# Score vectors as extra columns of the projections of two GAT layers, in halves of rows, with three banks in turn, on a four-layer graph network

## The chip, the cores and the metric

The kernel runs on the 8 cores of one Trainium2 chip. There are 16 graphs, and each core computes two of them whole ("graph 0" and "graph 1" below are the two of one core); the cores exchange nothing. The metric is device time in microseconds (us) of the slowest core, as the median of three runs.

## The reference, cut to what matters

A graph has N = 512 nodes with D = 128 features, and goes through four layers. Each adds its result to its input and normalizes the rows. The two layers that the change touches are the third and the fourth, called layer 2 and layer 3:

```python
x = _layernorm(x + _L0_gnn_ref(x, adj, ...))      # transformer, 8 heads
x = _layernorm(x + _L1_gnn_ref(x, L1_gnn_adj, adj, ...))  # 4 relations
x = _layernorm(x + _L2_gnn_ref(x, adj, L2_gnn_W, L2_gnn_a))
x = _layernorm(x + _L3_gnn_ref(x, adj, L3_gnn_W, L3_gnn_b, L3_gnn_a))

# layer 2
Wh = jnp.matmul(h, W)
s1 = jnp.einsum('bnf,f->bn', Wh, a1)
s2 = jnp.einsum('bnf,f->bn', Wh, a2)
e = jax.nn.leaky_relu(s1[:, :, None] + s2[:, None, :], negative_slope=ALPHA)
attn = jnp.where(adj > 0, e, NEG_INF)
attn = jax.nn.softmax(attn, axis=2)
h_prime = jnp.matmul(attn, Wh)
```

Layer 3 is the same with four heads of 32 features, and a bias on its projection. So both layers need, for each graph, a projection (512 x 128 by 128 x 128), one number for each node and head as a source of attention, one as its target, and then a 512 x 512 softmax per head (1 in layer 2, 4 in layer 3) times the projection.

## The kernel before, in words

A score tile is 128 rows by 512 columns of one head: 32 for each graph in layer 0, 4 in layer 2, 16 in layer 3. In layers 2 and 3 a tile goes through four engines. VectorE makes it (`mask`, L1336: target row plus mask of the edges), ScalarE applies the leaky ReLU with the source's number as bias (`prelu`, L1204) and the exponential (`exp`, L1147), TensorE transposes it in four pieces (`turn`, L869), VectorE or ScalarE copies it out of PSUM (`evac`, L1342 or L1152), and TensorE multiplies it by the projection (`sum2` L1054, `sum3` L882).

Ahead of the tiles of a layer stands a chain of small products. For layer 2: the rows y1 are transposed (`y1T`, L807) and copied (`y1T_out`, ScalarE, L1116, all 512 columns), a matmul makes the target row on all partitions (`targets`, L1015), four products with a vector give the source numbers (`s2`, L1032, copied by `s2_out`, L1469), and the projection follows (`wh`, L814, copied by `wh_out`, L1116). For layer 3: `y2T` (L807), `y2T_out` (L1116), `s3` (L1032: sources and targets of all heads, 8 columns), `s3_out` (VectorE, L1475 and L1476), four times `targets3` (four transposes of one target column spread over the partitions, L1025) and `targets_out` (ScalarE, L1214), and the projection `h3` (L814) with `h3_out` (VectorE, L1483). All products up to `h3` of one graph use one PSUM bank, one after another:

```python
gat_banks, sum_banks, target_banks = [gat, work[0]], [[acc, gat], [work[1], work[0]]], scores
```

At the end of layer 2, `pv2` (VectorE, L1488, L1491, L1376, L1378) divides a block of 128 rows, adds the residual and takes its statistics, GpSimd computes 1/sqrt (L766), and `block_norm` (L1384) writes the rows that `y2T` transposes. At the end of layer 3, `pv3`, `pv3T` (L1088) and `pv3_out` (L1499 to L1507) do the like.

The order of the work is set by `plan()`, a list scheduler that runs when the kernel is built: each step has a cost (`COSTS`), needs, and an urgency (the length of the way behind it, plus numbers of the table `URGENCY`, plus `HASTE` for graph 0), and steps whose possible starts fall in the same `SLACK` go by urgency. It gives each engine one list, and the engine runs through it in this order, waiting on semaphores. `plan` also chooses VectorE or ScalarE for an evacuation, and puts in matmuls on zeros (`warm_step`, L890) where TensorE would stand idle. In the core of the kernel the layers of the two graphs overlap: layer 0 of graph 1 with layer 1 of graph 0, the feed-forward of graph 1 (`up`, L965, `down`, L976) with layer 2 of graph 0, and layer 1 of graph 1 (`rel`, L996) with layer 3 of graph 0. Layers 2 and 3 of graph 1 come last.

## Time and profile before

| | |
|---|---|
| median of 3 runs | 221.09 us (220.8 to 221.57) |
| profiled execution | 220.83 us |
| span of its slowest core (7) | 219.0 us (cores: 214.6 to 219.0) |
| busy of the span: TensorE, VectorE, ScalarE, GpSimd | 91%, 82%, 75%, 21% |
| chain that ended last | TensorE 61%, VectorE 18%, ScalarE 8%, issue 8% |

The time of an execution holds 1.83 us that lie around the span. PE is TensorE's matmuls, PEld its weight loads, DVE VectorE, ACT ScalarE, POOL GpSimd, SP SyncE; L12 is line 12 of the kernel. A product of fp32 data shows two records for each matmul. A granted clock of 1.00 is TensorE's upper level of 2.4 GHz, and 0.50 the lower of 1.2 GHz; a number between them is a mean over a stretch that had both.

### The profile page before, as it was taken

The numbers are of one execution on the slowest core, as the hardware profiler recorded it, in microseconds if no ns is written. First come the engines' busy times: TensorE is split into PE (matmuls) and PEld (weight loads), VectorE is DVE, ScalarE is ACT, GpSimd is POOL, SyncE is SP. The second block draws the span as 40 slices with busy tenths as digits, with TensorE's granted clock in tenths as the row PEclk, the third lists the DMA queues.
The fourth block names the chain that finished last, engine by engine and source line by source line (L and its number), as shares of the span: only waits on it lengthen the run. The fifth ranks groups of instructions, "written<-read, shape, count | busy, mean of one in ns | idle before, by whom it ended". The sixth has DMA issues, their size and how long they took to land.

```text
span 219.0 us, 5434 instructions; the slowest of 8 cores (214.6 to 219.0 us)
## 1 busy us (share of the span) xinstructions
PE 199.1 (91%) x1879; PEld 146.0 (67%) x1879; DVE 179.3 (82%) x535; ACT 163.5 (75%) x329; POOL 45.3 (21%) x71
## 2 busy tenths in 40 slices
PE   6999899999999999999999988799999979867781
PEld 2436767778788788548978965357977938444570
DVE  7439899999999999924959989996989883599874
ACT  2459898999999869845729644999999611999770
POOL 8033019000403132100311434400220330001002
PEclk9999999999999999999999999999999995998878
DMA  4959983475694000000000000000000000000001
GB/s 111 182 141 133 142 234 111 92 149 140 179 123 69 3 0 4 1 3 0 0 3 0 4 1 0 0 3 1 3 4 12 12 0 27 0 0 6 0 12 36
DMA packets 8458, 10.64 MB, mean 49 GB/s; under 512 B 1296, under 2 KB 7184, under 8 KB 8432
## 3 DMA queue, kind: packets, MB, share of 16 engines
q1 hardware_dynamic: 5712, 7.02, 12.8%
q0 software_dynamic: 2432, 2.89, 9.8%
q10 hardware_dynamic: 288, 0.39, 0.5%
q8 instruction: 15, 0.25, 0.5%
q14 instruction: 11, 0.09, 0.1%
HBM read 10.30 MB, written 2.10 MB: 57 GB/s over the span
## 4 chain that ended last, share of the span: by engine, by line
PE 61%; DVE 18%; issue 8%; ACT 8%; DMA 2%; POOL 1%; DVEq 0%; POOLq 0%; ACTq 0%
PE tr_ps L869 16%; PE work_ps L996 10%; PE acc_ps L882 8%; DVE masked L1336 4%; PE work_ps L976 4%; PE scores_ps L913 4%; PE work_ps L965 3%; ACT probs L1147 2%; PE work_ps L882 2%; DVE probsT L1342 2%; DMA xT_s<-xT_in 2%; PE gat_ps L913 2%; PE work_ps L822 2%; PE work_ps L843 2%; ACT masked L1204 2%
## 5 line engine op out<-in xcount | busy, mean ns | idle before, releaser
L869 PE MATMUL tr_ps<-ident,probs 128*128 128x128 f32 x416 | 62.8, 281 | 7.1 <-ACT probs L1147 4.1
L869 PEld LDWEIGHTS tr_ps<-ident,probs 128*128 128x128 f32 x416 | 48.8, 144 | 18.5 <-ACT probs L1147 11.6
L1142 ACT ACTIVATE probs<-masked,negmax 128x512 f32<-128x512 f32 x64 | 44.7, 719 | 1.2 <-DVE negmax L1336 1.0
L1152 ACT ACTIVATE probsT<-tr_ps 128x512 f32<-128x512 f32 x70 | 40.2, 592 | 7.0 <-PE tr_ps L869 6.5
L1336 DVE CUSTOM_DVE_ANT_0 masked<-scores_ps,bias 128x512 f32<-128x512 f32 x51 | 34.4, 684 | 5.8 <-ACT probs L1142 4.5
L759 POOL TENSOR_TENSOR rstd<-mv,half_neg 128x2 f32<-128x2 f32 x16 | 13.6, 848 | 85.2 <-DVE mv L1370 85.2
L1147 ACT ACTIVATE probs<-masked 128x512 f32<-128x512 f32 x40 | 28.6, 719 | 0.4
L1204 ACT ACTIVATE masked<-masked,s_c 128x513 f32<-128x513 f32 x40 | 27.8, 718 | 0.5 <-DVE masked L1336 0.4
L1336 DVE CUSTOM_DVE_ANT_0 masked<-stack,adj_s 128x512 f32<-128x512 f32 x32 | 21.9, 688 | 6.6 <-ACT stack L1214 2.4
L1342 DVE COPY probsT<-tr_ps 128x512 f32<-128x512 f32 x34 | 23.2, 686 | 1.9 <-PE tr_ps L869 1.7
L996 PE MATMUL work_ps<-stack,y_parts 128*128 128x512 bf16 x96 | 22.5, 379 | 0.8 <-ACT y_parts L1186 0.8
L766 POOL TENSOR_TENSOR rstd<-mv,half_neg 128x1 f32<-128x1 f32 x16 | 9.3, 582 | 53.2 <-DVE mv L1378 53.2
L882 PE MATMUL acc_ps<-probsT,V 128*32 128x128 f32 x512 | 17.3, 276 | 0.0
L913 PE MATMUL scores_ps<-stack 128*128 128x512 bf16 x43 | 16.4, 381 | 0.2
L996 PEld LDWEIGHTS work_ps<-stack,y_parts 128*128 128x128 bf16 x96 | 9.1, 97 | 10.8 <-issue 1.6
L882 PEld LDWEIGHTS acc_ps<-probsT,V 128*32 128x32 f32 x512 | 13.0, 109 | 3.5 <-issue 3.5
L1336 DVE CUSTOM_DVE_ANT_0 masked<-gat_ps,bias 128x512 f32<-128x512 f32 x21 | 14.3, 682 | 0.9 <-ACT probs L1142 0.7
L890 PE MATMUL tr_ps<-warm_s 128*128 128x512 bf16 x37 | 12.5, 454 | 1.2 <-DVE warm_s L1254 1.2
L1214 ACT ACTIVATE stack<-scores_ps 128x512 f32<-128x512 f32 x8 | 4.7, 589 | 8.2 <-PE scores_ps L1025 8.2
L976 PE MATMUL work_ps<-rest_s,hT 128*128 128x128 f32 x64 | 8.7, 279 | 0.2 <-ACT hT L1177 0.2
L913 PE MATMUL gat_ps<-stack 128*128 128x512 bf16 x21 | 8.0, 382 | 0.8 <-DVE negmax L1336 0.8
L976 PEld LDWEIGHTS work_ps<-rest_s,hT 128*128 128x128 f32 x64 | 7.9, 191 | 1.2 <-issue 1.0
(171 smaller groups left out, 336.1 us busy)
## 6 DMA issues: line engine op xcount, KB each, us to landing
stack<-parts_d SPq DMA_DIRECT2D x42, 64.0 KB, 3.0
parts_d<-scratch SPq DMA_DIRECT2D x12, 128.0 KB, 2.1
adj_s<-adj_in POOLq DMA_DIRECT2D x2, 512.0 KB, 11.5
adjT_s<-adjT_in POOLq DMA_DIRECT2D x2, 512.0 KB, 9.8
rest_s<-rest_w_in SPq DMA_DIRECT2D x1, 896.0 KB, 6.1
more_s<-more_w_in SPq DMA_DIRECT2D x1, 578.0 KB, 12.3
x_s<-x_in SPq DMA_DIRECT2D x2, 256.0 KB, 11.4
out<-y SPq DMA_DIRECT2D x8, 64.0 KB, 1.6
```

The source lines that it names most:

```text
L759: nc.gpsimd.tensor_tensor(rstd[b][:, rows], mv[b][:, rows, 1], half_neg[:, rows], ALU.pow)\
L869: ins = nc.tensor.transpose(tr[t % 2][:, c * P:(c + 1) * P], probs[:, t % DEEP, c * P:(c + 1) * P], ident[:])
L882: ins = nc.tensor.matmul(into[32 * h:32 * h + 32, :], value(h), probsT[:, tiles[h] % TURNED_DEEP, q, :], start=(q == 0), stop=(q == C - 1) ...
L913: nc.tensor.matmul(scores0[t % len(scores0)][:], stack[b][:, 0, h, c * P:(c + 1) * P], stack[b][:, 1, h, :], start=True, stop=True).then_i ...
L976: ins = nc.tensor.matmul(ps[:, c * P:(c + 1) * P], left[:, f, c * P:(c + 1) * P], weights[:, f * P:(f + 1) * P], start=(f == 0 and c == ha ...
L996: ins = nc.tensor.matmul(ps[:], y0_parts[:, part, c, :], rel_masks[:, r, c, :], start=(part == c == 0), stop=(part == 2 and c == C - 1))
L1142: nc.scalar.activation(probs[:, t % DEEP, :], masked[:, t % DEEP, 0:N], ACT.Exp, bias=negmax[:, t:t + 1], scale=-1.0).then_inc(exp_done, 1)
L1147: nc.scalar.activation(probs[:, t % DEEP, :], masked[:, t % DEEP, 0:N], ACT.Exp, bias=masked[:, t % DEEP, N:N + 1], scale=-1.0, accum_out= ...
L1152: nc.scalar.activation(probsT[:, t % TURNED_DEEP], chunks(tr[t % 2]), ACT.Copy).then_inc(evac_act, 1)
L1204: nc.scalar.activation(masked[:, t % DEEP, 0:N + 1], masked[:, t % DEEP, 0:N + 1], ACT.Prelu, bias=s_c[b][:, c, n:n + 1], scale=ALPHA, alp ...
L1336: nc.vector.tensor_tensor_reduce(out=masked[:, t % DEEP, 0:N], in0=src, in1=bias[:, c, :], scale=scale, scalar=BIG, op0=ALU.add, op1=ALU.m ...
L1342: nc.vector.tensor_copy(probsT[:, t % TURNED_DEEP], chunks(tr[t % 2])).then_inc(evac_dve, 1)
```

## The change

- The score vectors (weights times attention vector, two columns for layer 2, eight for layer 3) are put beside the projection weights in SBUF by two small copies on GpSimd (a new step `augment`, after the weights are loaded and `prep` has made the vectors). `wh` becomes a product with 130 columns and `h3` one with 136, and `s2`, `s2_out`, `s3` and `s3_out` are gone.
- `targets` of layer 2 is now four transposes of the target column (a function `row_of`, which `targets3` uses too), after `wh_out`, not a matmul after `y1T_out`.
- `y1T`, `y1T_out`, `wh`, `wh_out`, `y2T`, `y2T_out`, `h3` and `h3_out` are done for each half of the rows (two blocks of 128). `wh_out` may be on VectorE or ScalarE, as `plan` chooses; it copies the two score columns first, then the projection. `h3_out` does the like.
- `y1T`, `wh`, `sum2`, `y2T`, `h3`, `targets3`, `sum3` and `pv3T` of both graphs take three banks in turn, in the order in which `plan` puts them; `targets` has a bank of its own.
- `COSTS` of the changed steps, the whole table `URGENCY` (its 240 or so numbers), `HASTE` (45 to 139) and `SLACK` (0.02 to 0.049) are others, so that the order of all engines moves. Among what moves: in layer 0, 4 evacuations go from ScalarE (51 to 47) to VectorE (13 to 17), and two steps `up_out` of graph 1 from VectorE to ScalarE.

The core of the diff:

```diff
-GAT = ["y1T", "s2", "wh", "y2T", "s3", "h3"]
...
         for half in range(HALVES):
-            step = add("y1T", b, half, halves[half], step)
-        y1T_out = add("y1T_out", b, 0, step)
-        targets = add("targets", b, 0, y1T_out)
-        scores = add("s2_out", b, 0, add("s2", b, 0, y1T_out))
-        wh = add("wh_out", b, 0, add("wh", b, 0, scores))
...
+            step = add("y2T_out", b, half, add("y2T", b, half, *y2[half * BLOCKS:(half + 1) * BLOCKS]))
+            scores.append(add("h3_out", b, half, add("h3", b, half, step)))
         for h in range(H3):
-            targets = add("targets_out", b, 1 + h, add("targets3", b, 1 + h, scores, targets, mask),
-                          ("rel", b, 3 * R - 1) if b else None)
+            add("targets_out", b, 1 + h, add("targets3", b, 1 + h, *scores), ("rel", b, 3 * R - 1) if b else None)
...
+LAST0 = ("mask", BATCH - 1, (0, *head_block(TILES0 - 1)))
+FIRST_FREE = [[None, None], [LAST0, LAST0, ("sums_out", BATCH - 1, SUMS0 // BLOCKS - 1)]]
...
-HASTE = 45
-SLACK = 0.02
+HASTE = 139
+SLACK = 0.049
...
-        gat_banks, sum_banks, target_banks = [gat, work[0]], [[acc, gat], [work[1], work[0]]], scores
+        gat_banks, row_bank = [gat, scores[0], acc], scores[1]
...
+            def augment_step(_b, _n):
+
+                pool.wait_ge(prep_ready, 1)
+                pool.wait_ge(rest_loaded, 16)
+                nc.gpsimd.tensor_copy(w["w2x"], wa_s[:, 0:2]).then_inc(augmented, 1)
+                nc.gpsimd.tensor_copy(w["w3x"], wa_s[:, 2:2 + 2 * H3]).then_inc(augmented, 1)
...
             def gat_begin(b, name):
-                n = GAT.index(name)
...
+                n = GAT.index((b, name))
+                bank = gat_banks[n % len(gat_banks)]
+                if n >= len(gat_banks):
+                    pe.wait_ge(gat_out[n % len(gat_banks)], n // len(gat_banks))
+                elif bank is acc:
+                    pe.wait_ge(acc_out, BATCH * HALVES * GROUPS)
+                else:
                     pe.wait_ge(masked_done, TILES0)
...
+            def scored(b, name, xt, half, weights):
+
+                pe.wait_ge(*gat_taken(b, f"{name[0]}{half}"))
+                pe.wait_ge(augmented, 2)
+                ps, n = gat_begin(b, f"{name[1]}{half}"), weights.shape[-1]
+                for k, c in enumerate(range(C)[chunks_of(half)]):
+                    ins = nc.tensor.matmul(ps[:, k * n:(k + 1) * n], xt[:, c * P:(c + 1) * P], weights, start=True, stop=True)
+                ins.then_inc(gat_done, 1)
...
+            def row_of(ps, columns):
+
+                for c in range(C):
+                    ins = nc.tensor.transpose(ps[:, c * P:(c + 1) * P], columns[:, c].broadcast_to([P, P]), ident[:])
+                return ins
 
             def targets_step(b, _n):
...
+                pe.wait_ge(ts2_ready[b], HALVES)
+                pe.wait_ge(masked_done, NUMBER[2, 0, 0, C - 1] + 1 if b else TILES0)
+                row_of(row_bank, ts2[b][:, :, 0:1]).then_inc(targets_done, 1)
...
-            def s2_step(b, _n):
-                source_scores(b, gat_begin(b, "s2"), y1T[b], slice(0, 1))
...
-            def s3_step(b, _n):
-                pe.wait_ge(*gat_taken(b, "y2T"))
-                source_scores(b, gat_begin(b, "s3"), y2T[b], slice(2, 2 + 2 * H3))
...
+            def wh_out_step(b, half):
+                ps, read = gat_take(b, f"wh{half}")
+                both, rows = ps[:, 0:BLOCKS * (P + 2)].rearrange("p (c k) -> p c k", c=BLOCKS), chunks_of(half)
+                nc.vector.tensor_copy(ts2[b][:, rows], both[:, :, P:]).then_inc(ts2_ready[b], 1)
+                nc.vector.tensor_copy(wh[b][:, rows], both[:, :, 0:P]).then_inc(read, 1)
```

What this does to the order of the instructions is shown at three places. Names are those of SBUF and PSUM buffers: `gat_ps`, `work_ps`, `acc_ps`, `scores_ps` and `tr_ps` are PSUM banks, `rest_s` and `more_s` hold weights, `gat_s`, `scratch` and `stack` are SBUF buffers used again for transposed rows, projections and target rows.

TensorE where layer 2 of graph 0 begins, beside the second half of graph 1's attention output (L937, `ctx`), before:

```order
L882 MATMUL acc_ps<-probsT,V 32x128 x16
L807 MATMUL gat_ps<-ident,y_0 128x128 x2
L807 MATMUL work_ps<-ident,x 128x128 x2
L937 MATMUL work_ps<-ident,ctx_s 128x128 x4
L1015 MATMUL scores_ps<-xT_s,wd_s 128x512
L1032 MATMUL gat_ps<-wa_s,xT_s 128x1 x4
L944 MATMUL work_ps<-ident,ctxn 128x128 x2
L965 MATMUL work_ps<-x1T,more_s 128x256 x2
L952 MATMUL work_ps<-more_s,ctxnT 128x128 x2
L814 MATMUL gat_ps<-rest_s,xT_s 128x128 x4
L976 MATMUL work_ps<-rest_s,hT 128x128 x4
```

The same place after the change (L828 transposes, L903 is the sum of layer 0, L986 `up`, L1037 the projection with its score columns, L958 `ctx`, L1046 `row_of`):

```order
L828 MATMUL work_ps<-ident,x 128x128 x2
L903 MATMUL acc_ps<-probsT,V 32x128 x16
L986 MATMUL work_ps<-x1T,more_s 128x256 x2
L1037 MATMUL acc_ps<-rest_s,xT_s 128x130 x2
L1037 MATMUL gat_ps<-rest_s,xT_s 128x130 x2
L958 MATMUL work_ps<-ident,ctx_s 128x128 x4
L986 MATMUL work_ps<-x1T,more_s 128x256 x2
L1046 MATMUL scores_ps<-ident,ts 128x128 x4
L965 MATMUL work_ps<-ident,ctxn 128x128 x2
L997 MATMUL work_ps<-rest_s,hT 128x128 x4
L973 MATMUL work_ps<-more_s,ctxnT 128x128 x2
```

The target row came third after the last `y_0` transpose and `ctx`; now the first `up` of graph 1 and both halves of `wh` stand ahead of `ctx`, and the target row comes after a second `up`.

TensorE where graph 1 passes from layer 2 to layer 3, before (L1088 is `pv3T` of graph 0, L1032 `s3`, L1025 `targets3`, L814 `h3`):

```order
L807 MATMUL work_ps<-ident,gat_s 128x128 x2
L890 MATMUL tr_ps<-warm_s 128x512 x3
L1088 MATMUL scores_ps<-ident,scratch 128x128
L807 MATMUL work_ps<-ident,gat_s 128x128 x2
L890 MATMUL tr_ps<-warm_s 128x512 x2
L1032 MATMUL work_ps<-wa_s,gat_s 128x8 x4
L1025 MATMUL scores_ps<-ident,t_c 128x128 x4
L814 MATMUL work_ps<-rest_s,gat_s 128x128 x4
L1025 MATMUL scores_ps<-ident,t_c 128x128 x4
L890 MATMUL tr_ps<-warm_s 128x512 x2
L1025 MATMUL scores_ps<-ident,t_c 128x128 x4
L890 MATMUL tr_ps<-warm_s 128x512 x2
```

After:

```order
L1065 MATMUL scores_ps<-gat_s,probsT 128x128 x4
L828 MATMUL acc_ps<-ident,gat_s 128x128 x2
L1037 MATMUL gat_ps<-rest_s,gat_s 128x136 x2
L911 MATMUL tr_ps<-warm_s 128x512 x4
L828 MATMUL scores_ps<-ident,gat_s 128x128 x2
L1037 MATMUL acc_ps<-rest_s,gat_s 128x136 x2
L911 MATMUL tr_ps<-warm_s 128x512 x2
L1046 MATMUL gat_ps<-ident,st 128x128 x4
L1046 MATMUL scores_ps<-ident,st 128x128 x4
L1046 MATMUL acc_ps<-ident,st 128x128 x4
L1046 MATMUL gat_ps<-ident,st 128x128 x4
L911 MATMUL tr_ps<-warm_s 128x512 x6
```

`s3` and the `pv3T` of graph 0 are gone from here, a half of `y2T` and of `h3` stands ahead of the other half, and the four target rows follow one another, into banks of their own.

VectorE at the same place, before (L1499 to L1378 behind it: a `pv3_out` of graph 0; L1475 and L1476: `s3_out`):

```order
L1499 RECIPROCAL rden_g<-den_g 128x4
L1502 TENSOR_TENSOR t_s<-scores_ps,rden_g 128x128
L1507 TENSOR_TENSOR t_s<-t_s,scratch 128x128
L1376 BN_STATS stats<-t_s 128x6
L1378 BN_AGGR mv<-stats 128x2
L1384 TENSOR_SCALAR y_0<-t_s,mv,rstd 128x128
L1475 COPY t_c<-work_ps 128x16
L1476 SCALAR_TENSOR_TENSOR s_c<-work_ps,c3s 128x4x4
L1384 TENSOR_SCALAR y_0<-t_s,mv,rstd 128x128
L1336 ISA masked<-stack,adj_s 128x512
L1336 ISA masked 128x1
L1483 TENSOR_TENSOR gat_s<-work_ps,rest_s 128x512
```

After, from the last `pv2` block of graph 1 (L1492) on:

```order
L1492 SCALAR_TENSOR_TENSOR t_s<-scores_ps,rden_g,y_1 128x128
L1381 BN_STATS stats<-t_s 128x6
L1383 BN_AGGR mv<-stats 128x2
L1481 TENSOR_TENSOR st<-gat_ps,c3s 128x16
L1483 TENSOR_TENSOR gat_s<-gat_ps,rest_s 128x256
L1389 TENSOR_SCALAR gat_s<-t_s,mv,rstd 128x128 x2
L1481 TENSOR_TENSOR st<-acc_ps,c3s 128x16
L1483 TENSOR_TENSOR gat_s<-acc_ps,rest_s 128x256
L1341 ISA masked<-stack,adj_s 128x512
L1341 ISA masked 128x1
```

The work for graph 0 that stood between the last block of layer 2 and the masks is gone from here, and `h3_out` comes ahead of the first mask (L1341).

## Rows read from the trace of the kernel before

**Rows 1.** The slowest core of the profiled execution: span and mean granted clock of TensorE.
```profile
core 7: 219.0 us, clock 0.966
```

**Rows 2.** Windows, core 7: stretch, length, then busy us and count: PE, PEld, DVE, ACT, POOL; clock.
```profile
30.00:90.00 60.00, 59.87 (x750) 46.87 (x749) 58.42 (x176) 55.02 (x105) 15.29 (x18) 1.00 0.42 89
...
110.00:139.00 29.00, 26.79 (x228) 21.77 (x220) 24.56 (x88) 16.81 (x36) 9.00 (x12) 1.00 0.01 2
...
140.00:165.00 25.00, 24.89 (x238) 17.49 (x236) 21.32 (x60) 24.62 (x57) 2.62 (x4) 1.00 0.01 3
...
180.00:185.00 5.00, 4.65 (x22) 4.56 (x23) 1.88 (x8) 0.60 (x1) 0.55 (x1) 0.51 0.11 30
...
190.00:212.00 22.00, 16.23 (x162) 11.68 (x162) 19.33 (x51) 20.07 (x48) 1.60 (x2) 0.84 0.02 4
```

**Rows 3.** Timeline, core 7, graph 1 enters layer 3: start, duration, engine, instruction, idle before it.
```profile
176.54 0.20 DVE L1378 BATCH_NORM_AGGREGATE mv<-stats 128x2 f32<-128x9 f32 x1
...
178.45 0.35 DVE L1384 TENSOR_SCALAR gat_s<-t_s,mv,rstd 128x128 f32<-128x128 f32 x1
...
178.85 0.33 PE L807 MATMUL work_ps<-ident,gat_s 128*128 128x128 f32 x1 [0.83 <-DVE gat_s L1384]
...
179.22 0.60 ACT L1116 ACTIVATE gat_s<-work_ps 128x512 f32<-128x512 f32 x1 [5.23 <-PE work_ps L807]
...
179.96 1.69 PE L1032 MATMUL work_ps<-wa_s,gat_s 128*128 128x8 f32 x8 [0.35 <-ACT gat_s L1116]
...
181.78 0.17 DVE L1476 SCALAR_TENSOR_TENSOR s_c<-work_ps,c3s 128x16 f32<-128x16 f32 x1
...
182.00 1.12 PE L1025 MATMUL scores_ps<-ident,t_c 128*128 128x128 f32 x4 [0.35 <-DVE s_c L1476]
...
183.88 0.69 DVE L1336 CUSTOM_DVE_ANT_0 masked<-stack,adj_s 128x512 f32<-128x512 f32 x1 [1.55 <-ACT stack L1214]
...
189.31 0.59 ACT L1214 ACTIVATE stack<-scores_ps 128x512 f32<-128x512 f32 x1
...
190.49 1.33 ACT L1204 ACTIVATE masked<-masked,s_c 128x513 f32<-128x513 f32 x2
...
193.13 1.33 ACT L1204 ACTIVATE masked<-masked,s_c 128x513 f32<-128x513 f32 x2
```

**Rows 4.** Timeline, core 0, the same place: its first and its last event.
```profile
175.88 0.20 DVE L1378 BATCH_NORM_AGGREGATE mv<-stats 128x2 f32<-128x9 f32 x1
...
189.12 1.33 ACT L1204 ACTIVATE masked<-masked,s_c 128x513 f32<-128x513 f32 x2
```

**Rows 5.** Timeline, core 7, the start of layer 2 of graph 0.
```profile
112.68 0.38 ACT L1112 ACTIVATE x1T<-work_ps 128x256 f32<-128x256 f32 x1
...
112.84 1.12 PE L1015 MATMUL scores_ps<-xT_s,wd_s 128*128 128x512 f32 x2
...
113.80 0.95 PE L1032 MATMUL gat_ps<-wa_s,xT_s 128*128 128x1 f32 x8
...
114.86 1.03 PE L965 MATMUL work_ps<-x1T,more_s 128*128 128x256 f32 x4
...
116.17 1.06 PE L814 MATMUL gat_ps<-rest_s,xT_s 128*128 128x128 f32 x8
```

**Rows 6.** Timeline, core 7, from layer 3 of graph 0 to layer 2 of graph 1.
```profile
132.92 0.65 PE L1025 MATMUL scores_ps<-ident,t_c 128*128 128x128 f32 x4 [0.28 <-DVE s_c L1476]
...
135.18 0.69 DVE L1336 CUSTOM_DVE_ANT_0 masked<-stack,adj_s 128x512 f32<-128x512 f32 x1
...
139.64 1.67 PE L996 MATMUL work_ps<-stack,y_parts 128*128 128x512 bf16 x7 [0.78 <-ACT y_parts L1186]
...
164.60 0.69 DVE L1336 CUSTOM_DVE_ANT_0 masked<-scores_ps,bias 128x512 f32<-128x512 f32 x1 [0.20 <-PE scores_ps L1015]
```

**Rows 7.** Groups of instructions by line, all of the span: count, then busy and mean ns.
```profile
L1342 DVE COPY probsT<-tr_ps 128x512 f32<-128x512 f32 x34 | 23.2, 686 | 1.9 <-PE tr_ps L869 1.7
```

**Rows 8.** Timeline of POOL, core 7, around the place of its new copies.
```profile
74.04 0.70 POOL L759 TENSOR_TENSOR rstd<-mv,half_neg 128x2 f32<-128x2 f32 x1 [3.65 <-DVE mv L1370]
```

More of the change, by code:

```diff
@@ L340, in plan @@
     done, engine_of, free_at = {}, {}, dict.fromkeys((TENSOR, SCALAR, VECTOR, GPSIMD), 0.0)
-    order, uses, frees = [], [], [None, None]
+    order, uses, frees = [], ([], []), [list(free) for free in FIRST_FREE]
     tiles, at = [], {}
@@ L367, in limits @@
             return before
-        return [frees[-2]] if opens(stage, b, n) and frees[-2] else []
+        if opens(stage, b, n):
+            free = frees[WORKS][-len(FIRST_FREE[WORKS])]
+            return [free] if free else []
+        return [frees[GATS][-len(FIRST_FREE[GATS])]] if gat_opens(stage, n) else []
     while ready:
@@ L1058, in y2T_step @@
             def y2T_step(b, half):
[L1059 to L1067 removed]
+                transposes(gat_begin(b, f"y2T{half}"), lambda c: y2[b][:, c, :], gat_done, (b, 4), half)
```

307 lines of the change are left out of this document (137 added, 170 removed), and 51 rows, old and new, of the table URGENCY.

## The prediction

> **What bounds the kernel now.** I read the cores first. Core 7 sets the time: 219.0 us of span [rows 1], and 1.83 us lie around it, so the profiled execution took 220.83. The median of the runs is 0.26 more, 221.09; my sum is made against 220.83 and the 0.26 is put on at the end.
>
> The windows come next [rows 2]; see there how the bound changes hands. From 30 to 90, the layers 0, TensorE is busy 59.87 of 60 us and VectorE 58.42; ScalarE has room. From 140 to 165 ScalarE is busy 24.62 of 25, and TensorE 24.89. From 190 to 212, the tiles of layer 3 of graph 1, ScalarE has 20.07 of 22. Between these lies a hole: from 180 to 185 ScalarE works 0.60 us out of 5 and VectorE 1.88, while TensorE looks busy at a granted clock of 0.51, nearly all of it at 1.2 GHz. Nothing else is left there to overlap with, since graph 0 is done.
>
> The timeline of that hole [rows 3] is the third view. The statistics of the last layer 2 block of graph 1 are complete at 176.74 (176.54 + 0.20). Only at 190.49 has ScalarE done its first two tiles of layer 3 and copied the last target row (189.31), after which two tiles take a steady 2.64 us (190.49 to 193.13). The hole so costs 13.75 us. On core 0 it is 13.04, from 176.08 to 189.12 [rows 4].
>
> **The change part by part.** *The hole.* Its links now are: the last rows normalized at 178.45, behind a piece of graph 0; the transpose at 178.85; one copy of 512 columns, 0.60; `s3`, 1.69 for 8 records; two score copies to 181.95; the first target row, 1.12; its copy, and the first mask at 183.88 [rows 3]. Then the other target rows come one by one through two banks, the fourth copied at 189.31, since each waits for a copy and for `h3`.
>
> After the change, counted from the end of the statistics: the reciprocal root on GpSimd, 0.70 by its nearest row [rows 8], under which VectorE does `h3_out` of the first half, ready long before; two normalizations of 0.35, to 1.4; two transposes, some 0.45 (0.33 is recorded for a part of them, 178.85), to 1.85; a copy of half the width, 0.38 by a 256-column copy [rows 5], to 2.2; half of `h3`, which is half of 1.06 by the projection of layer 2 [rows 5], to 2.75; the score addition, 0.17 by its neighbour at 181.78, to 2.9; the first target row, 0.65 at full clock [rows 6], to 3.6; and about 0.4 for six hand-overs between engines, to 4.0. The score columns widen `h3` by 8 in 128, which is 0.03. Four target copies of 0.60 follow without a gap, because each row has a bank by then, to 6.4, and two tiles of 2.64, to 9.0. So **the gain is 13.75 - 9.0 = 4.75 us** on core 7; with core 0's hole it would be 4.05. The first mask would come 4.7 after the last statistics, not 7.14.
>
> How far this rests on `s3` is seen in the rows: eight records of a one-column product took 0.95 at full clock (113.80) [rows 5], so small products are not cheap here, and `s3` as a separate link is worth the 1.69 of its row. The Trainium skill, "TensorE: Matmul & The Clock Gate", section "Wait — 56ns, not 53.3ns?", says that starts of matmuls follow one another by no less than about 25 ns however few the columns; eight records would be 0.2 us by it, an estimate, the hole would give 1.5 less, and the sum would come to 219.2. The row stands against reading that floor as the price: it shows 0.12 us for each record, so I keep the row.
>
> *Graph 0's layer 2.* Removed: `s2` 0.95, and 1.12 for the target row against 0.65 for four transposes [rows 5, 6]; with `s3` and its like this is some 2.5 us of TensorE for each graph. I count none of it but `s3` above, since the stretches where it lies end by other engines or by hand-overs. Moved: `ctx` of graph 1's last half now stands behind one more half of `up` (1.03 for its 4 records, 114.86) and both halves of `wh` (1.06, 116.17), and the target row behind another `up` (1.03). So ahead of the target row's end stand, `ctx` itself apart, 1.03 + 1.06 + 1.03 + 0.65 where 1.12 stood: 2.65 later. I carry this to the first mask of layer 3 of graph 0: 135.18 becomes some 137.9 [rows 6].
>
> Does it reach the end? Layer 1 of graph 1 started at 139.64 behind these target rows and turns; in the new order fewer stand ahead of it, and I get 138.4. After that comes the stretch with ScalarE 24.62 of 25 busy, where late work can't be made up. Nothing lost is the lower end, 2.7 the upper; as one part of what feeds ScalarE comes 1.2 earlier and the other 2.7 later, I take the middle, **1.35 us lost**.
>
> *Layer 0.* Four evacuations move to VectorE: 4 x 0.686 [rows 7] is 2.74, against 60 - 58.42 = 1.58 of room. TensorE gets nothing new, and ScalarE four copies less. Between nothing and 2.74 - 1.58 = 1.2 us lost; I take 0, because TensorE at 59.87 is nearer to being the bound than VectorE, and keep 1.2 for a rival.
>
> *The two copies on GpSimd* stand ahead of its work at 74.04, before which it was idle for 3.65 us [rows 8]. At 0.70 each, the price of a small row there, they are covered, and what they feed is needed after 112. Without this cover, 1.4 us would meet a reciprocal root. I count 0. *The halves* cost ScalarE two copies of 0.38 for one of 0.60, +0.16 each, four times a core; beside its idle time in the hole and before layer 2 of graph 0 this is nothing, and the tail after the last exponential has the same steps as before.
>
> Sum: 220.83 - 4.75 + 1.35 = 217.43, plus 0.26: **217.7 us**.
>
> **The rivals.**
> *Larger gain.* The 2.65 of delay in graph 0 doesn't carry, because ScalarE had idle time there before, and layer 1 of graph 1 starting 1.2 earlier does. Then 217.7 - 1.35 - 1.2 = 215.1. For it: ScalarE is busy only 16.81 of the 29 us from 110 to 139 [rows 2]. Against it: what it waits for there is a chain, all of which moves. Chance 0.19.
>
> *VectorE becomes the bound of layer 0.* The 1.2 above are lost: 218.9. For it 58.42 of 60; against it that ScalarE gets shorter by as many copies. Chance 0.13.
>
> *The clock.* The hole shows 0.51 with one bank in use for all of it, and 190 to 212 a mean of 0.84 [rows 2]. If products that pass from bank to bank, with short waits between them, leave TensorE at 1.2 GHz through the hole and more of layer 3, the links cost more: `s3` shows 1.69 where `s2`, as many records at full clock, shows 0.95, and a target row 1.12 against 0.65, so y2T, `h3` and the row, 1.6 us at full clock, gain about 1.3. In the last stretch 16.23 us of TensorE at 0.84 become 19.5 at 0.70, 3.3 more, of which I let 2.0 reach the path as ScalarE is the fuller. 217.7 + 3.3 = 221.0. The Trainium skill, the same page, section "A second HAM failure mode: psum-queue depth-cycling", says just this of a kernel that cycles through PSUM banks: TensorE idles for moments between groups often enough that its clock goes back and forth. The trace so far shows the clock falling in the hole without any cycling, and the change makes the hole shorter. Chance 0.09.
>
> *Slower.* The three banks tie the two graphs together. Between the end of layer 3 of graph 0 and the first masks of layer 2 of graph 1, each product waits for the copy of the third one before it, often the other graph's: a `wh` of graph 1 for a `pv3_out` of graph 0, which VectorE does behind masks. TensorE runs its list in order, so transposes of ready tiles stand behind the waiting product, and ScalarE, full until then, runs dry. One tile is 1.32 us of ScalarE; four tiles held up are 5.3, less 0.7 that the later start of graph 1 leaves free: 217.7 + 4.6 = 222.3. It decides from where the first mask of layer 2 of graph 1, now at 164.60 [rows 6], comes 4.75 later, at 169.4; I expect 166. For it: that stretch has no room on two engines. Against it: each wait is for a copy of 0.3 to 0.7 us, planned ahead. Chance 0.14.
>
> **How the numbers follow.** Forecast 0.45, larger gain 0.19, layer 0 0.13, clock 0.09, slower 0.14. A measurement of this kernel can tell about 0.3%, 0.66 us, from no change. The clock case at 221.0 lies within that; the three ahead of it lie below: faster 0.77, same 0.09, slower 0.14. The range goes down to 213.8, the larger gain with a hole 1.3 shorter than I walked it (hand-overs hidden, and prelus between the target copies), and up to 221.5, past the clock case; it leaves out the slower case.
>
> **What would show it.** In the profile of the changed kernel: no products of one or eight columns. In the hole, the first mask about 4.7 us after the last statistics, four target copies back to back, and two tiles done at 9.0. The first mask of graph 0's layer 3 at about 137.9. Layer 0 of equal length at 90. The first mask of graph 1's layer 2 near 166. I am wrong if the hole is not shorter by at least 3 us, if that mask comes after 169.4, or if the clock from 190 on lies well below 0.84.

## The result and the profile after

The changed kernel takes 218.19 us (median of 4 runs, 217.84 to 218.69) against 221.16 of the kernel before in the same comparison; the ratio is 0.9867, with a 95% interval from 0.984 to 0.9894. The profiled execution took 218.33 us, of which 216.3 are the span of its slowest core. Executions in which the cores of one die ran at a lower clock, or which took over 1.5% longer than the fastest, are left out of all ratios.

The cores come first. These two answer to [rows 1, 4]; the other cores lie between 211.8 and 215.7.

```profile
core 0: 214.9 us, clock 0.990
...
core 7: 216.3 us, clock 0.974
```

The windows of core 7 answer to [rows 2]: stretch, length, then busy time and count of TensorE, its weight loads, VectorE, ScalarE and GpSimd, and the granted clock.

```profile
30.00:90.00 60.00, 58.50 (x746) 46.83 (x735) 58.86 (x172) 53.59 (x102) 15.31 (x20) 1.00 0.43 88
...
110.00:139.00 29.00, 25.79 (x223) 21.42 (x211) 23.18 (x86) 16.52 (x38) 9.45 (x13) 0.94 0.01 2
...
140.00:165.00 25.00, 24.33 (x224) 17.68 (x226) 22.00 (x65) 24.70 (x59) 1.95 (x3) 1.00 0.01 2
...
180.00:185.00 5.00, 4.53 (x30) 3.07 (x30) 2.17 (x8) 2.75 (x6) 0.00 (x0) 1.00 0.01 3
...
190.00:212.00 22.00, 15.44 (x184) 11.25 (x184) 17.96 (x51) 17.93 (x42) 2.15 (x3) 0.84 0.02 5
```

TensorE is idle for 1.5 us of the layers 0, where it was idle for 0.13, and VectorE has gained 0.44 of busy time. From 110 to 139 the granted clock is 0.94; part of that stretch ran at 1.2 GHz, which none of it did before. From 180 to 185 ScalarE works 2.75 us where it worked 0.60, at full clock.

The timeline of the hole on core 7 answers to [rows 3]: start, duration, engine, instruction, and idle time ahead of it.

```profile
178.55 0.20 DVE L1383 BATCH_NORM_AGGREGATE mv<-stats 128x2 f32<-128x9 f32 x1
...
179.01 0.17 DVE L1481 TENSOR_TENSOR st<-gat_ps,c3s 128x16 f32<-128x16 f32 x1 [0.26 <-PE gat_ps L1037]
...
179.43 0.59 DVE L1389 TENSOR_SCALAR gat_s<-t_s,mv,rstd 128x128 f32<-128x128 f32 x2
...
179.92 0.50 PE L828 MATMUL scores_ps<-ident,gat_s 128*128 128x128 f32 x2 [0.15 <-DVE gat_s L1389]
...
180.45 0.38 ACT L1119 ACTIVATE gat_s<-scores_ps 128x256 f32<-128x256 f32 x1 [2.33 <-PE scores_ps L828]
...
180.89 0.73 PE L1037 MATMUL acc_ps<-rest_s,gat_s 128*128 128x136 f32 x4 [0.47 <-ACT gat_s L1119]
...
181.65 0.17 DVE L1481 TENSOR_TENSOR st<-acc_ps,c3s 128x16 f32<-128x16 f32 x1 [1.63 <-PE acc_ps L1037]
...
181.88 0.65 PE L1046 MATMUL gat_ps<-ident,st 128*128 128x128 f32 x4
...
182.63 0.60 ACT L1119 ACTIVATE stack<-gat_ps 128x512 f32<-128x512 f32 x1 [1.80 <-PE gat_ps L1046]
...
183.12 0.59 ACT L1119 ACTIVATE stack<-scores_ps 128x512 f32<-128x512 f32 x1
...
183.36 0.69 DVE L1341 CUSTOM_DVE_ANT_0 masked<-stack,adj_s 128x512 f32<-128x512 f32 x1 [1.20 <-issue]
...
184.09 0.60 ACT L1119 ACTIVATE stack<-gat_ps 128x512 f32<-128x512 f32 x1
...
184.59 1.32 ACT L1207 ACTIVATE masked<-masked,st 128x513 f32<-128x513 f32 x2
...
187.22 1.32 ACT L1207 ACTIVATE masked<-masked,st 128x513 f32<-128x513 f32 x2
```

The last statistics end at 178.75, the first half's score addition is made under the reciprocal root (179.01), the first mask starts 4.61 us after the statistics, and the next pair of tiles begins at 187.22, 8.47 us after them, where it was 13.75.

The way into it, on the same core, answers to [rows 5, 6].

```profile
112.10 1.13 PE L986 MATMUL work_ps<-x1T,more_s 128*128 128x256 f32 x4
...
113.07 0.61 PE L1037 MATMUL acc_ps<-rest_s,xT_s 128*128 128x130 f32 x4
...
113.96 0.60 PE L958 MATMUL work_ps<-ident,ctx_s 128*128 128x128 f32 x4
...
115.27 0.60 PE L1046 MATMUL scores_ps<-ident,ts 128*128 128x128 f32 x4
...
116.00 0.69 DVE L1341 CUSTOM_DVE_ANT_0 masked<-scores_ps,bias 128x512 f32<-128x512 f32 x1 [0.68 <-PE scores_ps L1046]
...
133.68 1.27 PE L1037 MATMUL acc_ps<-rest_s,scratch 128*128 128x136 f32 x4 [0.47 <-ACT scratch L1119]
...
138.17 0.69 DVE L1341 CUSTOM_DVE_ANT_0 masked<-stack,adj_s 128x512 f32<-128x512 f32 x1
...
139.33 1.02 PE L1017 MATMUL work_ps<-stack,y_parts 128*128 128x512 bf16 x4 [0.54 <-ACT y_parts L1189]
...
166.57 0.69 DVE L1341 CUSTOM_DVE_ANT_0 masked<-scores_ps,bias 128x512 f32<-128x512 f32 x1
```

`up` and `wh` stand ahead of `ctx` (113.96) and a second `up` ahead of the target row (115.27). The second half of graph 0's `h3` takes 1.27 us where graph 1's takes 0.73: that is the low clock of the window above.

The two copies on GpSimd, next to [rows 8]:

```profile
69.50 0.18 POOL L797 COPY rest_s<-wa_s 128x2 f32<-128x2 f32 x1
...
69.62 0.18 POOL L798 COPY rest_s<-wa_s 128x8 f32<-128x8 f32 x1
```

Marks like these can be read on each core, and behind layer 0 the same work gives nearly the same distance on all cores where the clock is full, to 0.02 us in most stretches. So the span is cut into stretches below, which tell apart what the total time mixes. They are medians of the eight cores, with the least and the most, each worked out from the timelines as the distance of two starts or ends. The line "start" is the first mask of layer 0, which comes when the loads allow.

```
                      before                 after                change
start                 15.13 (14.36-16.54)    14.38 (13.33-15.98)  -0.75
first mask of layer 0
  to its last sum     94.31 (94.01-95.58)    95.68 (95.42-95.98)  +1.37
to first mask of
  layer 2, graph 0     3.39 (3.39-3.40)       4.91 (4.91-4.91)    +1.52
to first mask of
  layer 3, graph 0    21.08 (21.07-21.09)    21.89 (21.82-22.17)  +0.81
to first mask of
  layer 2, graph 1    29.41 (29.40-29.43)    28.40 (28.39-28.56)  -1.01
to its last
  statistics          12.13 (12.12-12.14)    12.19 (12.18-12.20)  +0.06
hole: to two tiles
  of layer 3 done     13.04 (11.56-13.86)     8.57 (8.56-8.58)    -4.47
to the end            27.46 (26.34-29.14)    27.85 (26.82-29.18)  +0.39
```

Here the hole ends with the exponential's last record and not with the next start, which adds 0.10 to the numbers of core 7. The hole was of a different length on each core, with the clock, and is the same on all of them now. The median core's span fell by 1.8 us (216.2 to 214.4) and the slowest one's by 2.7; differences of medians do not add up to these.

### The profile page after: what moved, and what is told of

The parts are those of the page before. It is cut to its first block, busy times and chain, and to the rows that moved or that the text cites. A ratio compares the mean times of both kernels' runs of the same rounds, so it can differ in the third digit from the quotient of the medians.

```text
span 216.3 us, 5405 instructions; the slowest of 8 cores (211.8 to 216.3 us)
## 1 busy us (share of the span) xinstructions
PE 190.8 (88%) x1844; PEld 141.0 (65%) x1844; DVE 181.0 (84%) x542; ACT 162.6 (75%) x333; POOL 44.3 (20%) x73
## 4 chain that ended last, share of the span: by engine, by line
PE 49%; DVE 20%; ACT 14%; issue 13%; DMA 2%; POOL 1%; DVEq 0%; POOLq 0%; ACTq 0%
PE tr_ps L890 13%; PE acc_ps L903 6%; ACT probs L1150 6%; PE work_ps L1017 4%; ACT masked L1207 4%; DVE masked L1341 4%; PE scores_ps L934 4%; PE work_ps L997 3%; PE work_ps L864 2%; PE work_ps L986 2%; DVE probsT L1347 2%; PE gat_ps L934 2%; DMA xT_s<-xT_in 2%; PE work_ps L843 2%; DVE stats L1372 2%
## 5 line engine op out<-in xcount | busy, mean ns | idle before, releaser
L1145 ACT ACTIVATE probs<-masked,negmax 128x512 f32<-128x512 f32 x64 | 43.6, 724 | 3.4 <-DVE negmax L1341 3.3
L1155 ACT ACTIVATE probsT<-tr_ps 128x512 f32<-128x512 f32 x67 | 38.3, 594 | 6.7 <-PE tr_ps L890 6.0
L1341 DVE CUSTOM_DVE_ANT_0 masked<-scores_ps,bias 128x512 f32<-128x512 f32 x51 | 33.9, 685 | 3.6 <-PE scores_ps L934 1.6
L774 POOL TENSOR_TENSOR rstd<-mv,half_neg 128x2 f32<-128x2 f32 x16 | 12.0, 751 | 85.0 <-DVE mv L1375 84.7
L1347 DVE COPY probsT<-tr_ps 128x512 f32<-128x512 f32 x37 | 24.9, 684 | 1.9 <-PE tr_ps L890 1.9
L1341 DVE CUSTOM_DVE_ANT_0 masked<-stack,adj_s 128x512 f32<-128x512 f32 x32 | 21.6, 686 | 4.1 <-ACT probs L1150 2.5
L1207 ACT ACTIVATE masked<-masked,st 128x513 f32<-128x513 f32 x32 | 21.9, 717 | 0.5 <-DVE masked L1341 0.5
L903 PE MATMUL acc_ps<-probsT,V 128*32 128x128 f32 x512 | 17.3, 276 | 0.0
L1341 DVE CUSTOM_DVE_ANT_0 masked<-gat_ps,bias 128x512 f32<-128x512 f32 x21 | 14.4, 684 | 3.1 <-PE gat_ps L934 3.0
L903 PEld LDWEIGHTS acc_ps<-probsT,V 128*32 128x32 f32 x512 | 13.0, 109 | 3.3 <-issue 2.6
L911 PE MATMUL tr_ps<-warm_s 128*128 128x512 bf16 x30 | 9.9, 455 | 1.2 <-DVE warm_s L1258 1.2
L997 PE MATMUL work_ps<-rest_s,rel_sums 128*128 128x128 f32 x64 | 8.5, 276 | 0.1
L997 PEld LDWEIGHTS work_ps<-rest_s,rel_sums 128*128 128x128 f32 x64 | 8.0, 191 | 0.7 <-issue 0.4
```

Source lines behind the costliest of these rows:

```text
L774: nc.gpsimd.tensor_tensor(rstd[b][:, rows], mv[b][:, rows, 1], half_neg[:, rows], ALU.pow)\
L903: ins = nc.tensor.matmul(into[32 * h:32 * h + 32, :], value(h), probsT[:, tiles[h] % TURNED_DEEP, q, :], start=(q == 0), stop=(q == C - 1) ...
L997: ins = nc.tensor.matmul(ps[:, c * P:(c + 1) * P], left[:, f, c * P:(c + 1) * P], weights[:, f * P:(f + 1) * P], start=(f == 0 and c == ha ...
L1145: nc.scalar.activation(probs[:, t % DEEP, :], masked[:, t % DEEP, 0:N], ACT.Exp, bias=negmax[:, t:t + 1], scale=-1.0).then_inc(exp_done, 1)
L1155: nc.scalar.activation(probsT[:, t % TURNED_DEEP], chunks(tr[t % 2]), ACT.Copy).then_inc(evac_act, 1)
L1207: nc.scalar.activation(masked[:, t % DEEP, 0:N + 1], masked[:, t % DEEP, 0:N + 1], ACT.Prelu, bias=source, scale=ALPHA, alpha=1 / ALPHA).t ...
```

## The experiments

Each changes one thing in the changed kernel unless it says otherwise. Steps are moved in the engines' lists behind `plan()`, and the banks are then counted anew in the new order; a short function does it:

```diff
 PLANNED, USES = plan()
+def put(engine, step, ahead_of):
+    PLANNED.remove((engine, *step))
+    PLANNED.insert(PLANNED.index((engine, *ahead_of)), (engine, *step))
```

The times came from several chips, and in most traces some cores took 1 to 6 us longer in the first stretch than others of the same execution. Edits behind layer 0 leave that stretch as it is, so they are not the reason. What such a core does shows on core 1 of the run two_banks below, where the stretch took 101.37 us: TensorE waits 4.38 us for a load, and then its granted clock falls to the lower level.

```profile
29.82 0.61 PE L934 MATMUL scores_ps<-stack 128*128 128x512 bf16 x1 [4.38 <-DMA stack<-parts_d]
...
30.00:35.00 5.00, 5.00 (x15) 2.72 (x15) 2.33 (x6) 2.24 (x4) 2.37 (x3) 0.51 0.37 109
```

So verdicts are read from the stretches, and ratios stand beside them. The ratios of s3_back, piece_back and late_g0, timed in a later comparison than the change, are higher than their stretches account for. With the length that each edit adds taken off, they would leave the change itself a gain of 1.4, 0.4 and 0.5 us, an estimate, where the result above has 3.0. How much of the gain reaches the slowest core is therefore not settled; whether the kernel before waits for that load as long in such executions was not traced.

**s3_back: one more small product in the hole.** The result of the added product is not used.

```diff
                 ps, n = gat_begin(b, f"{name[1]}{half}"), weights.shape[-1]
+                if b and half and name[1] == "h3":
+                    for c in range(C):
+                        nc.tensor.matmul(ps[:, 300 + 8 * c:308 + 8 * c], xt[:, c * P:(c + 1) * P],
+                                         wa_s[:, 2:2 + 2 * H3], start=True, stop=True)
```

> Edit: in the second half of h3 of graph 1, eight records of an 8-column product with the score vectors (the old s3, its result not used) stand ahead of the projection again. Theory (the hole is a chain, small products are priced by their rows): the way from the last statistics of layer 2 to two tiles done grows from 8.47 us by 0.95 to 1.03, and the time by about 1.0 (ratio to the kernel before about 0.991). Rival (a start-to-start floor of some 25 ns is the price): by 0.2 (0.988). Rival (the product is hidden behind other work in the hole): 0 (0.987).

The product as it ran on core 7:

```profile
183.29 0.97 PEld L1038 LDWEIGHTS acc_ps<-wa_s,gat_s 128*128 128x128 f32 x8 [0.67 <-ACT gat_s L1122]
183.29 1.06 PE L1038 MATMUL acc_ps<-wa_s,gat_s 128*128 128x8 f32 x8 [0.47 <-ACT gat_s L1122]
```

The hole is 9.46 us on all cores, 0.89 more, a little under the theory and far from both rivals; the stretches behind layer 0 otherwise stay. The ratio is 0.9978 (0.9947 to 1.0008). So the hole is a chain, and eight records of 8 columns cost 0.11 us each in it. The Trainium skill's floor of some 25 ns between starts ("TensorE: Matmul & The Clock Gate", "Wait — 56ns, not 53.3ns?") would have made that 0.2 in all, an estimate; the measurement decides against using it as the price of these products. Each record here has a weight load of its own, and the eight loads fill 0.97 us of the 1.06.

**hole_whole: the first half of graph 1's second passage held back until all rows are there.** The products and copies stay in halves.

```diff
+put(TENSOR, ("y2T", 1, 0), ("y2T", 1, 1))
+put(TENSOR, ("h3", 1, 0), ("h3", 1, 1))
+put(VECTOR, ("h3_out", 1, 0), ("h3_out", 1, 1))
             def y2T_step(b, half):
+                if b and half == 0:
+                    pe.wait_ge(*ln_rows(b, 4, C - 1))
```

> Edit: in graph 1, y2T and h3 of the first half of rows wait for all rows and come right ahead of the second half, h3_out of the first half behind the last normalizations. Theory (the halves pay because the first half is done before the last statistics): two transposes 0.4, half of h3 0.5 to 0.7 and the first half's score addition and bias on VectorE come into the hole, partly beside each other: the hole grows by 0.8 to 1.2 and the time with it (ratio about 0.991). Rival (the halves bring nothing, the last normalizations and hand-overs set the chain): 0 to 0.3.

Four cores show a hole of 8.87 to 8.88 us, the other four 10.39 to 10.49; the ratio is 0.9963 (0.9931 to 0.9994). Neither theory has both. The window from 184 to 186 and the last half of `h3` on core 0, then on core 1:

```profile
184.00:186.00 2.00, 2.00 (x9) 1.62 (x8) 0.46 (x2) 0.28 (x1) 0.00 (x0) 0.50 0.00 0
...
182.90 1.01 PE L1056 MATMUL acc_ps<-rest_s,gat_s 128*128 128x136 f32 x4
```

```profile
184.00:186.00 2.00, 2.00 (x15) 1.31 (x14) 1.47 (x5) 2.00 (x5) 0.00 (x0) 1.00 0.00 0
...
182.17 0.62 PE L1056 MATMUL acc_ps<-rest_s,gat_s 128*128 128x136 f32 x4
```

At full clock the early first half saves only 0.30. But with both halves late, TensorE is busy only 0.58 of the 2 us from 180 to 182 on core 0, and then the clock falls to 1.2 GHz on half of the cores, for 1.5 to 1.6 us more. The other half of the cores run the same instructions at full clock. So most of what the early half is worth on the first four is that it gives TensorE work in the hole. What one copy and one product of full width would cost there was not tried. In all runs that kept the steps of the hole in their order, the clock was 1.00 there on every core; it fell on some cores in this run and the next, which move some of them.

**piece_back: graph 0's last `pv3_out` back into the hole.**

```diff
+put(TENSOR, ("pv3T", 0, 3), ("y2T", 1, 0))
+put(VECTOR, ("pv3_out", 0, 3), ("h3_out", 1, 0))
+put(VECTOR, ("block_norm", 0, (5, 3)), ("mask", 1, (3, 1, 0, 0)))
+put(GPSIMD, ("block_rstd", 0, (5, 3)), ("block_rstd", 1, (5, 0)))
```

> Edit: the last pv3_out of graph 0 (with its transpose on TensorE) goes back between the last pv2 of graph 1 and h3_out on VectorE, where the kernel before had such a piece. Theory (ahead of the last statistics VectorE waits for ScalarE's tiles, so this piece is hidden there and costs only in the hole): the hole grows by 1.2 to 1.4 us, the statistics do not end earlier, the time grows by 1.0 to 1.4 (ratio 0.992). Rival (the shorter hole is partly work moved across its border): the last statistics end 1.2 to 1.4 earlier, the time stays within 0.3.

The piece and what waits behind it, on core 0:

```profile
178.10 0.18 DVE L1520 RECIPROCAL rden_g<-den_g 128x4 f32<-128x4 f32 x1
...
179.29 0.20 DVE L1403 BATCH_NORM_AGGREGATE mv<-stats 128x2 f32<-128x9 f32 x1
...
179.52 0.17 DVE L1501 TENSOR_TENSOR st<-gat_ps,c3s 128x16 f32<-128x16 f32 x1
```

The hole is 9.76 us, 1.19 more (11.24 and 11.28 on two cores whose clock fell there), and the last statistics come 12.19 after the first mask of layer 2, as without the edit. The ratio is 1.0035 (1.001 to 1.0061). So this work is free ahead of the statistics and costs 1.2 us behind them, and that it is gone from the hole is the new order's doing. The kernel before had two such pieces there (from 177.03 and from 178.72 on core 7); the second ran beside the transposes and `s3`.

**late_g0: does a delay of graph 0's layer 2 carry?**

```diff
+                for _again in range(3 if b == 0 else 0):
+                    row_of(row_bank, ts2[b][:, :, 0:1])
                 row_of(row_bank, ts2[b][:, :, 0:1]).then_inc(targets_done, 1)
```

> Edit: the target row of layer 2 of graph 0 is made four times instead of once (the last one counts), which delays its first mask by some 1.3 to 1.8 us and adds nothing else. Theory A (ScalarE is full from the start of layer 3 of graph 0 to the hole, so a later start carries whole): all later marks and the time move by 1.3 to 1.8 (ratio 0.993 to 0.995). Theory B (my middle in the prediction): about half of it. Rival C (ScalarE's waits ahead of layer 3 take it up): 0 to 0.3.

The target row on core 0:

```profile
114.47 1.91 PE L1046 MATMUL scores_ps<-ident,ts 128*128 128x128 f32 x16
```

The first mask comes 6.22 us after the last sum, 1.31 more; then 21.65, 28.39, 12.19 and 8.56 follow. Of the 1.31 only 0.2 is made up, so 1.1 us carry: that is nearest to theory A, and my middle doesn't hold. The ratio, 1.0031 (0.9996 to 1.0067), is more than 1.1 us can make; the first stretch was wider in the traced execution, 98.74 on one core.

**two_banks: the third bank taken away.**

```diff
-        gat_banks, row_bank = [gat, scores[0], acc], scores[1]
+        gat_banks, row_bank = [gat, scores[0]], scores[1]
```

> Edit: the order stays, but the products of layers 2 and 3 take two banks in turn, gat and the first score bank, not three. Theory (the third bank lets the products of one half start while the other half is copied): in the hole the target rows wait for copies of 0.5 us each, and the halves of h3 for their copies: 0.3 to 1.0 us longer; between layer 3 of graph 0 and layer 2 of graph 1 up to 1. Rival (the third bank is spare): all stretches within 0.2.

This edit, g0_warm, fill_tail and l0_evacs are read from one execution each (221.28, 219.75, 217.16 and 222.08 us, for 220.71 of the kernel before), so only their stretches count. The hole is 9.19 us (+0.62) on all cores, and from layer 3 of graph 0 to layer 2 of graph 1 it takes 29.68 (+1.28). The target rows in the hole, on core 0:

```profile
185.11 0.60 PE L1046 MATMUL scores_ps<-ident,st 128*128 128x128 f32 x4
...
185.87 0.59 ACT L1119 ACTIVATE stack<-scores_ps 128x512 f32<-128x512 f32 x1
...
186.11 0.62 PE L1046 MATMUL gat_ps<-ident,st 128*128 128x128 f32 x4 [0.40 <-ACT stack L1119]
...
186.83 0.60 ACT L1119 ACTIVATE stack<-gat_ps 128x512 f32<-128x512 f32 x1 [0.37 <-PE gat_ps L1046]
```

The third row waits for the first copy, and the copies that followed one another by 0.49 us (182.63, 183.12 after) now have 0.96 between the second and the third. The third bank is worth 1.9 us in this order of work, which was tuned for three.

**l0_evacs, l0_order: where layer 0 lost 1.37 us.** The first gives three copies of transposed tiles of graph 0 back to ScalarE (its short function takes a step out of VectorE's list and puts it into ScalarE's, ahead of the step named second). The other puts the first 467 planned steps, up to the last score tile of layer 0, into the order of the kernel before, and onto its engines: among them five copies go back to ScalarE.

```diff
+to_scalar(("evac", 0, (0, 0, 5, 0)), ("exp", 0, (0, 0, 6, 0)))
+to_scalar(("evac", 0, (0, 0, 4, 1)), ("exp", 0, (0, 0, 5, 1)))
+to_scalar(("evac", 0, (0, 0, 6, 1)), ("evac", 0, (0, 0, 7, 1)))
```

```diff
+PLANNED = FIRST_STEPS + [step for step in PLANNED if step[1:] not in done and step[1] != "first_warm"]
```

> Edit: three evacuations of layer 0 of graph 0 go from VectorE's list back to ScalarE's, at the place of their transposes. Theory (VectorE became the bound of the first half of layer 0): the way from the first mask of layer 0 to its last sum, 95.4 to 96.0 us after the change against 94.0 to 94.6 before, falls by 0.8 to 1.4; all later stretches stay. Rival (the new order of graph 0's heads, not the engine of the copies, costs it): it stays within 0.3.

> Edit: all four engines do their first steps, up to the last score tile of layer 0, in the order of the kernel before; from there on the order of the change. Theory (the order of layer 0, not the engine of some copies, costs the 1.4 us): first mask to last sum of layer 0 goes from 95.4 to 96.0 back to 94.0 to 94.6, later stretches stay (hole 8.57, layer 2 to layer 3 of graph 0 21.83, then 28.40), and the time falls by 1.0 to 1.4 against the change. Rival (the added steps themselves, the copies on GpSimd or the changed preparation of the weights, cost it): it stays above 95.2.

With three copies on ScalarE the stretch grows to 98.02 us (median), 2.3 more: my theory falls. With the old order and engines it is 95.17, more than the 94.0 to 94.6 expected, and 94.72 in the last run below, which has the same edit. The first 32 masks alone, worked out from the cores, go from 38.7 back to 37.3, where the kernel before has 37.1. So the larger part of the loss lies in the new plan of layer 0, not in the steps that the change adds. The second edit takes back order and engines together, so which of them costs it stays open; in the new order, copies on ScalarE alone make it worse. A rest of 0.4 to 0.9 is left, perhaps where the old order meets the new one. The time has the ratio 0.9893 (0.9855 to 0.9931), which decides nothing.

**g0_warm and fill_tail: the clock.**

```diff
+for n in (4, 4):
+    at = next(i for i in range(at + 1, len(PLANNED)) if PLANNED[i][:2] == (TENSOR, "warm"))
+    PLANNED[at] = (TENSOR, "warm", 0, (PLANNED[at][3][0], n))
```

```diff
+for tile, n in ((2, 0), 4), ((0, 1), 4), ((2, 1), 1), ((0, 2), 4), ((2, 2), 1), ((3, 2), 1), ((0, 3), 2), ((1, 3), 1), ((2, 3), 1):
+    PLANNED.insert(PLANNED.index((TENSOR, "turn", 1, (3, 1, *tile))), (TENSOR, "fill", 0, n))
+PLANNED.insert(PLANNED.index((TENSOR, "sum3", 1, 3)), (TENSOR, "fill", 0, 2))
...
+            def fill_step(_b, n):
+                pe.wait_ge(masked_done, NUMBER[2, 1, 0, C - 1] + 1)
+                keep_warm(row_bank, n)
```

> Edit: in graph 0's passage to layer 3 the two fillings of two matmuls on zeros become four each. Theory (the 0.34 us by which some cores take longer from the first mask of layer 2 to that of layer 3, 22.17 against 21.83, are the lower clock): all eight cores show 21.8 to 21.9 and a granted clock of 1.00 there. Rival (the fillings delay the row transposes behind them): 22.0 or more on all cores.

> Edit: in layer 3 of graph 1, 25 matmuls on zeros into the row bank, free by then, stand ahead of transposes that wait for a tile. Theory (the spread of the stretch from two tiles done to the end, 26.8 to 29.2 us, is the clock): the granted clock there is 1.00 on all cores and the stretch 26.4 to 27.0 on all. Rival (the fillings come in the way or ScalarE bounds the stretch anyway): 27.8 or more as before, or no smaller spread.

With more matmuls on zeros in graph 0's passage all cores need 21.84 to 21.86 us there at a granted clock of 1.00, and none 22.17. That fits the theory and doesn't show it: l0_order and late_g0, without them, kept the clock on all cores (21.80 to 21.82 and 21.64 to 21.66), and in the other runs with the old fillings one to four of eight cores lost it. In the last stretch the edit puts in 21 matmuls on zeros, not the 25 of the expectation. With them it takes 26.40 to 26.46 on all cores, and 26.40 to 26.48 in the last run below, where it took 26.82 to 29.18. The windows of core 7 with them:

```profile
190.00:195.00 5.00, 4.36 (x53) 2.93 (x53) 4.79 (x12) 5.00 (x13) 0.00 (x0) 1.00 0.01 3
...
205.00:210.00 5.00, 2.49 (x40) 1.55 (x40) 3.19 (x13) 1.34 (x3) 1.62 (x3) 1.00 0.09 26
```

In the changed kernel without them, the same windows showed 3.72 and 4.33 us of TensorE at 0.66. The clock is 1.00 on all cores until TensorE's work ends, so this theory holds. The fillings go to a bank that nobody else uses by then, so they wait for no copy. Nor do they cost time: the shortest such stretch on any core of the runs without them is 26.40, too.

**no_table, no_table_before: structure without a tuned order.**

```diff
-URGENCY = {
...
+URGENCY = {}
```

> Edit: the changed kernel with an empty table of urgencies (HASTE and SLACK as changed), so its order is the planner's own; to be set beside the kernel before with an empty table. Theory (most of the gain is the structure: halves, score columns, three banks): it is 2 to 5 us faster than that one. Rival (the gain is in the tuned order): they lie within 1.5 us.

> Edit: the kernel before with an empty table of urgencies (HASTE and SLACK as before). Both theories: slower than the kernel before with its table, by 3 to 12 us; the distance to the changed kernel with an empty table decides, see there.

The changed kernel takes 263.52 us without its table, ratio 1.2001 (1.1905 to 1.2097), the kernel before 242.75, ratio 1.1017 (1.0968 to 1.1066). The theory falls, and so does its rival: by the planner's own order the new structure is 21 us slower. `HASTE` and `SLACK` differ between the two, too. The stretches tell more than the total. In the medians, the changed kernel loses 6.6 us in layer 0, 8.9 on the way to layer 2 of graph 0, 4.2 on the way to layer 2 of graph 1 and 2.2 in the last stretch. But its hole, from the last statistics to two tiles done, is 9.88 us, where the kernel before has 12.51, and on core 0 neither holds a piece of graph 0. The statistics and the copy of the fourth target row there, without the table, in the kernel before and then in the changed one:

```profile
197.03 0.20 DVE L1333 BATCH_NORM_AGGREGATE mv<-stats 128x2 f32<-128x9 f32 x1
...
207.88 0.59 ACT L1169 ACTIVATE stack<-scores_ps 128x512 f32<-128x512 f32 x1
```

```profile
220.17 0.20 DVE L1338 BATCH_NORM_AGGREGATE mv<-stats 128x2 f32<-128x9 f32 x1
...
225.80 0.60 ACT L1074 ACTIVATE stack<-gat_ps 128x512 f32<-128x512 f32 x1
```

The copy starts 5.43 us after the statistics where it was 10.65. So the structure shortens the hole without a tuned order, and most of what the table pays for lies elsewhere. Whether the banks that go round over both graphs make the order matter more is not shown. The old table in the new structure wasn't run: the planner finds no order with it.

**joined: what pays, together** (l0_order, g0_warm and fill_tail).

> Edit: the order of layer 0 as in the kernel before (l0_order), four matmuls on zeros at each of the two fillings of graph 0's passage (g0_warm), and the 25 into the row bank in layer 3 of graph 1 (fill_tail), together. Theory (these stretches add up): first mask to last sum 94.4 to 95.7 us, then 4.91, 21.8, 28.4, hole 8.57, and from two tiles done to the end 26.4 on all cores; the slowest core gains 1.5 to 2.5 us on the change, so a ratio to the kernel before of 0.976 to 0.983. Rival (the clock lost in one stretch is lost in another, or the early loads hide it): ratio 0.985 or more.

The stretches are 94.72, 4.91, 21.83, 28.39, 12.19, 8.57 and 26.42 us, as expected; the ratio is 0.983 (0.9786 to 0.9875), 217.37 us against 221.19, at the edge of what the theory allows. It is the fastest by its middle, though its interval overlaps that of the change. Three cores of the eight:

```profile
core 0: 211.3 us, clock 0.997
...
core 1: 215.6 us, clock 0.986
...
core 7: 213.3 us, clock 0.997
```

What is left between them is the start and the first stretch: 98.48 us on core 1, 94.1 to 95.9 on the others.

## Why the prediction held, point by point

**The whole.** 218.19 for 217.7, within the range. The forecast's mechanism, a shorter hole against a later graph 0, is the one that ran, but its terms are right as a sum and not each by itself, and part of that is luck. On core 7 I had 3.40 us of gain, and the two traces show 2.75: the hole gave some 0.5 more than I said, and the first mask of layer 0 came 1.33 earlier, a term that I didn't have. Against it stand 3.30 lost up to the first mask of graph 1's layer 2, where I had 1.35, and 0.53 in the last stretch. The early start depends on the loads (other traces of the changed kernel have it at 14.4 to 15.5 us in the median), so it can't be booked to the change.

**The hole** was put at 4.75 us of gain on core 7 and gave 5.28. The first mask came 4.61 after the statistics for a forecast of 4.7. The term that was too big is that of the target copies: I took 0.60 each, their duration, and they start 0.49 apart (182.63 to 184.09), 0.45 less for four. Half of `h3` took 0.73 for my 0.55, which the other links made up. Taken back one at a time, the parts cost: `s3` 0.89 at full clock, graph 0's piece 1.19, the third bank 0.62, the early half 0.30 at full clock. These need not add up, and they leave some 2 us on core 7. What remains is the low clock of the old hole, the single file of target rows and copies of whole width; these were not taken apart. That the structure alone shortens the hole, by 2.6 us, shows without the tables (no_table).

**Graph 0's layer 2** was to bring its first mask 2.65 later and to lose 1.35 by the last statistics of graph 1. The four stretches between give +1.52 + 0.81 - 1.01 + 0.06 = 1.38. The sum is right by luck. The first mask was 1.52 later and not 2.65. Of the difference, 0.67 are transposes of `y` and `x` that stood behind the last sum and now run ahead of it, and some 0.4 is that both `up` and the two halves of `wh` follow one another by 0.97, 0.87 and 0.89 us (112.10 to 115.27), less than the durations that I added. On the way to layer 3, 0.75 more was lost at full clock, for a reason that stays open, and another 0.34 on cores whose clock fell. A delay carries nearly whole (late_g0) and not by half. And 1.01 came back in the next stretch. I named the earlier start of the relations for that. They started at 139.33 for 139.64 where I had 138.4, but 1.16 us after the first mask of layer 3 on core 7 where it was 4.46. ScalarE's list offers another reason: all four target copies now start ahead of its first tile of layer 3 (136.70 to 138.28, the tile at 139.06), where two did. Neither was tried, so the cause of the 1.01 stays open. That the first mask of graph 0's layer 3 came at 138.17 for my 137.9 is luck as well: core 7 started 1.33 earlier and lost 1.72 in layer 0.

**Layer 0** I took at 0 with 1.2 as its bound, and it lost 1.37. That step failed, in its size and its mechanism: I looked only for the engine's room (58.42 of 60) and priced moved copies, while the whole plan of layer 0, the order of its tiles too, had changed. VectorE's busy time from 30 to 90 rose by 0.44 us, not by the 2.74 that I had priced. The rival came true in its size (1.2), not in its reason: with three copies given back to ScalarE the layer took longer still.

**The clock** did not fall where I looked: the hole ran at 1.00 on all cores with three banks in turn. So the rule of the Trainium skill that I held against the change ("TensorE: Matmul & The Clock Gate", "A second HAM failure mode: psum-queue depth-cycling") did not show in the hole, and taking a bank away made things slower. It fell in graph 0's passage (0.34) and it still falls in the last stretch, where the spread between the cores is 2.4 us (2.8 before).

**The slower case** was to decide at 169.4 for the first mask of graph 1's layer 2; it came at 166.57, for an expected 166, but that is 3.30 us later than before if counted from the first mask of layer 0, where I had 1.35. The larger gain did not come, as the delay carried.

**GpSimd's copies** took 0.18 each, not the 0.70 of the nearest row, ahead of 6.35 us of idle time.

**The slowest core.** The hole's old spread of 2.3 us between the cores is gone, and part of the timed gain lies there: the median core gained 1.8 us, the slowest 2.7. I had summed along core 7, the one with the longest hole, which is the right core for the metric and overstates the mean.
